# Layer 0's edge loop: one-hots and the attention product on GpSimd, one weighting operation of 328 columns, one operation for the gates

## The chip, the cores and the metric

The kernel runs on one NeuronCore of a Trainium2 chip. Its time is the device time of one execution in microseconds (us); the figure that counts is the median of the runs. In the text the engines have the profile's names: PE (TensorE matmuls), PEld (its weight loads), DVE (VectorE), ACT (ScalarE), POOL (GpSimd), SP (the queue that starts most DMAs).

## The reference, cut to what matters

The program is four layers of graph network, each with a residual and a layer norm. The change touches only the edge loop of layer 0, an attention layer over 100,000 edges that are sorted by destination:

```python
m1_s, m1_v = _cg_tp(msg_s, msg_v, y0, y1, w1...)     # first product, from gathered rows
a = (m1_s @ W_alpha).reshape(e, H, AS_)              # H = 4 heads, AS_ = 16
a = jnp.where(a > 0, a, 0.2 * a)
a = jnp.sum(a * alpha_dot, axis=-1, keepdims=True)   # one logit per edge and head
ex = jnp.exp(a - amax[dst])                          # amax: the largest logit of a destination
den = jax.ops.segment_sum(ex, dst, num_segments=n)
alpha = ex / (den[dst] + 1e-16)
val_v = val_v * jax.nn.sigmoid(val_s @ Wg)[..., None]
m2_s, m2_v = _cg_tp(val_s, val_v, y0, y1, w2...)     # second product
h = ...                                              # 4 heads x (16 scalars + 24 vector parts)
agg = jax.ops.segment_sum(alpha * h, dst, num_segments=n)
```

The kernel sums `ex * h` and `ex` together, so each head has 41 columns, 40 of `h` and one of `ex`, and divides later. It keeps a running maximum for a block of 128 destinations and rescales the sums when that maximum grows.

## The kernel before, in words

The edges are bucketed by blocks of 128 destination nodes. A tile is 256 edges, two groups `g` of 128 edges on the partitions, all of one block; there are 440 tiles. `layer0_edges` is a software pipeline of five stages that is written out by hand: `pipeline` (L1510) calls one `step` for each engine, with the tiles `a` (newest), `b`, `c`, `d`, `e` (oldest), one tile apart. Every engine does its part of all five tiles in a step, in the order in which its `step` is written, and semaphores hold each operation until its inputs are there and its output buffer is free. Four steps make one turn of the hardware loop. Nothing reorders the work: an engine that waits holds everything that is written behind it.

The steps that the text follows, with their lines:

- PE, in its order: L1716 sums tile `e` through its one-hots; L1696 transposes `d`'s second product (eight transposes, "the turn of d"); L1724 spreads the new maxima of `d` to its edges; L1732 and L1734 transpose `a`'s edge features and one-hots; L1743 and L1746 make `h` of `d`; L1696 transposes `b`'s first product ("the turn of b"); L1757 fetches `a`'s destination rows; L1761 makes `a`'s radial weights; L1768 and L1771 make logits and values of `b`; L1705 transposes the masked logits of `c`.
- DVE, in its order: `message` of `b` (L1789); `highest` of `d` (L1832, needs L1705 of the step before); `maxima` of `d` (L1839, L1841, the copy L1845); `one_hot` of `a` (two of L1853); `distances` of `d` (L1795, needs PE L1724); `product_vector` of `b` (L832 to L865, needs GpSimd's part at L850); `logits` of `c` (L1801 the larger of x and 0.2 x, L1804 the product with the attention vector, L1808 the sum); `gates` of `c` (two of L1813); `keep` of `e` (L1867, L1871); `weigh` of `d` (two of L1881 and the copy L1884); `product_vector` of `c` (L834 to L858); `spread` of `c` (four of L1825, needs ACT L1652, and PE L1705 waits for it).
- ACT ends its step with the tile `b` whose values PE L1771 has just made: L1668 (tanh), L1672 (0.2 x), L1678 and L1680, which signals `squashed`. Before that it copies the turned products (L1621), writes six products for each of `b` and `c` (L812; the turn of `b` on PE waits for the first), and L1652.
- POOL: its part of `b`'s product (L800, L801, L803; five operations after `message`), two gathers of `a`'s source rows (L1585), its part of `c`'s product (after `gates`), and in the first 98 of 110 turns two scatters of another table (L1572).

DVE begins a step with two register loads of the block numbers of `d` and `e` (`block_of`, L1525).

Of the kernel before, what the change touches and what calls it, by code (L numbers as in the profile page):

```python
# [11 lines left out]
P = 128  # L12
G = 2
# [51 lines left out]
def build(nc, ins, out, N, E, CH):  # L65
# [8 lines left out]
    with ctx:  # L74
# [23 lines left out]
        def sig4(name, per=1, steps=0):  # L98
            return sig(name, per, steps, 4)
# [1347 lines left out]
        def layer0_edges(L):  # L1447
# [25 lines left out]
            gated = sig4("gated_e", 1, NP)  # L1473
            leak = sig4("leak", 3, NP)
            xm_ready = sig4("xm_ready", 1, NP)
# [11 lines left out]
            kept = sig4("kept", 1, NP)  # L1487
            zeroed_acc = mark("sums_zeroed", 1)
            src_rows_in = [sem(f"src_rows_in{h}") for h in range(2)]
# [37 lines left out]
            with nc.Block() as block:  # L1527
# [37 lines left out]
                def _(po):  # L1565
# [24 lines left out]
                    def part(i, u, sv, ready, used, slot, pooled):  # L1590
# [25 lines left out]
                def _(ac):  # L1616
# [6 lines left out]
                    def step(at):  # L1623
# [24 lines left out]
                        if c:  # L1648
                            ac.wait_ge(minus_ready.h, minus_ready.done(*c))
                            ac.wait_ge(leak.h, leak.done(*c))  # L1650
                            for h in range(4):
# [129 lines left out]
                def _(ve):  # L1781
                    nc.vector.memset(ACC[:, 0:8200], 0.0)
                    nc.vector.memset(ACC[:, 8200:8200 + NBX * 4], -NEG).then_inc(zeroed_acc.h, 1)
                    ve.wait_ge(zeroed_acc.h, zeroed_acc.at(1))

# [6 lines left out]
                    def distances(i, u):  # L1792
# [3 lines left out]
                                                ALU.subtract).then_inc(dlt_ready.h, 1)  # L1796

                    def logits(i, u):

                        ve.wait_ge(squashed.h, squashed.done(i, u))  # L1800
                        nc.vector.tensor_tensor(la[:, :, :], pVv[:, :, 0:64], lk[:, :, :], ALU.max)\  # L1801
                            .then_inc(leak.h, 1)
                        ve.wait_ge(leak.h, leak.done(i, u, 1))
                        nc.vector.tensor_tensor(la2[:, :, :], la[:, :, :],  # L1804
                                                W["ad"][:, :].unsqueeze(1).to_broadcast([P, G, 64]), ALU.mult)\
                            .then_inc(leak.h, 1)
                        ve.wait_ge(leak.h, leak.done(i, u, 2))
                        nc.vector.reduce_sum(a4[:, u % 2], la2[:, :, :].rearrange("p g (h d) -> p g h d", h=4), AX.X)\  # L1808
                            .then_inc(leak.h, 1)

                    def gates(i, u):
                        for g in range(G):
                            last = nc.vector.tensor_tensor(  # L1813
                                vsv[:, u % 2, g, 64:160].rearrange("p (i c) -> p i c", i=3),
                                pVv[:, g, 160:256].rearrange("p (i c) -> p i c", i=3),
                                th2[:, g, 64:96].unsqueeze(1).to_broadcast([P, 3, 32]), ALU.mult)
                        last.then_inc(gated.h, 1)

                    def spread(i, u):

                        ve.wait_ge(xm0_ready.h, xm0_ready.done(i, u))
                        ve.wait_ge(leak.h, leak.done(i, u, 3))
# [12 lines left out]
                    def maxima(i, u, block):  # L1835
# [5 lines left out]
                        nc.vector.tensor_tensor(mdiff[:, u % 2, :], mrow, mnew[:, u % 2, :], ALU.subtract)\  # L1841
                            .then_inc(mnew_ready.h, 1)
                        ve.wait_ge(mnew_ready.h, mnew_ready.done(i, u))
                        ve.sem_inc(ve_tick, 1)
                        nc.vector.tensor_copy(mrow, mnew[:, u % 2, :])  # L1845

                    def one_hot(i, u):
                        s4 = u % 4
                        ve.wait_ge(rec_in[s4].h, rec_in[s4].at(i * 32 + 32))

                        ve.wait_ge(summed.h, summed.free(i, u, 4))
                        for g in range(G):
                            last = nc.vector.tensor_scalar(oh[:, s4, g, :], iota1[:, :], rec[:, s4, g, 0:1], None,  # L1853
                                                           ALU.is_equal)
                        last.then_inc(oh_ready.h, 1)

# [16 lines left out]
                    def weigh(i, u):  # L1873
# [4 lines left out]
                        ve.wait_ge(summed.h, summed.free(i, u))  # L1878
                        for g in range(G):
                            hv = hw[:, s2, g, :].rearrange("p (h f) -> p h f", h=4)  # L1880
                            nc.vector.tensor_tensor(  # L1881
                                hv[:, :, 0:40], pHv[:, g, :].rearrange("p (h f) -> p h f", h=4),
                                pex[:, s2, g, :].unsqueeze(2).to_broadcast([P, 4, 40]), ALU.mult)
                        last = nc.vector.tensor_copy(  # L1884
                            hw[:, s2].rearrange("p g (h f) -> p g h f", h=4)[:, :, :, 40], pex[:, s2])
                        last.then_inc(hw_ready.h, 1)

                    def step(at):
# [3 lines left out]
                        if e:  # L1892
                            block_e = block_of(ve, *e)
# [24 lines left out]
                        if d:  # L1918
                            weigh(*d)
                        if c:  # L1920
                            i, u = c
# [4 lines left out]
                            spread(*c)  # L1926

                    pipeline(ve, step)
                    ve.wait_ge(kept.h, kept.done(QP - 1, 3))

# [56 lines left out]
```

## Time and profile before

| what | value |
|---|---|
| median of 3 runs | 12827.53 us (12801.49 to 12836.38) |
| the profiled execution: its own time | 12837.27 us |
| its span in the trace | 12835.6 us |
| mean granted TensorE clock | 0.845 |
| busy in the span | PE 80%, PEld 56%, DVE 71%, ACT 55%, POOL 50% |
| layer 0's edge loop | about 1590 to 6865 us of the span |

The whole span holds stages with different limits, so the busy shares of the page say little about the loop; the views below are cut to the loop. In a timeline row the first number is the start, the second how long the group of equal instructions took, and the bracket at the end says how long the engine had been idle and what released it. A group `x8` is eight instructions in one row. Granted clock 1.00 is 2.4 GHz, 0.50 is 1.2 GHz.

### The profile page before, as it was taken

What the parts mean: (1) busy time and instruction counts of PE and PEld (TensorE: products, weight loads), DVE (VectorE), ACT (ScalarE), POOL (GpSimd) and SP (SyncE); (2) the same over time, 40 slices, a digit from 0 to 9 for tenths busy, and PEclk for the clock granted to TensorE, in tenths of its full rate; (3) what the DMA queues carried; (4) which work ended last, traced back from release to release, by engine and by line L of the source; (5) the groups of instructions that cost most, each with busy time, mean ns of one, the idle gap of its engine ahead of it and who ended that gap; (6) DMA issues with size and microseconds to landing.
All of it is one profiled execution on the core that took longest, in us unless ns stands there. A gap on an engine that the chain in (4) does not pass through costs nothing. (4 is left out here: it accounts for less than half of the span.)

```text
span 12835.6 us, 246808 instructions
## 1 busy us (share of the span) xinstructions
PE 10277.7 (80%) x47382; PEld 7223.7 (56%) x47383; DVE 9156.7 (71%) x32304; ACT 7099.4 (55%) x26304; POOL 6379.2 (50%) x9502
## 2 busy tenths in 40 slices
PE   4421399999999999999998888889788889788887
PEld 2111277777777777777777444447333337444446
DVE  6711188888888888888885899981555553888993
ACT  0001166666666666666664555553666663666763
POOL 0676555555555555555541555550445550455550
PEclk9855588888888888888886999995999995899995
DMA  6433211111111111111111333340222231333341
GB/s 247 58 65 68 55 29 28 29 28 28 28 28 29 28 29 28 29 28 28 23 16 27 79 85 85 84 80 14 49 50 51 51 52 21 75 83 84 86 84 24
DMA packets 1770222, 672.72 MB, mean 52 GB/s; under 512 B 1583055, under 2 KB 1649035, under 8 KB 1770123
## 3 DMA queue, kind: packets, MB, share of 16 engines
q0 software_dynamic: 219136, 411.56, 13.0%
q1 hardware_dynamic: 1543930, 255.98, 12.0%
q10 hardware_dynamic: 7056, 4.02, 0.1%
q8 instruction: 43, 0.70, 0.0%
q14 instruction: 57, 0.46, 0.0%
HBM read 504.60 MB, written 162.14 MB: 52 GB/s over the span
## 5 line engine op out<-in xcount | busy, mean ns | idle before, releaser
L962 POOL DMA_INDIRECT shared<-table,rec x2640 | 2565.1, 972 | 2805.5 <-issue 1098.1
L1044 PE MATMUL bank<-tp,oh 128*128 128x480 f32 (+1 forms) x5280 | 2429.4, 556 | 6.6 <-DVE tp L1121 4.5
L996 ACT ACTIVATE tp<-tp,rec 128x64 f32<-128x64 f32 x7920 | 2029.6, 335 | 196.5 <-DVE tp L1092 122.7
L1036 PE MATMUL bank<-w_fc,hT 128*128 128x448 f32 x2640 | 1381.7, 606 | 739.6 <-ACT hT L980 493.5
L1621 ACT ACTIVATE shared<-bank 128x512 f32<-128x512 f32 x1760 | 1002.7, 596 | 1291.0 <-PE bank L1696 1275.2
L1696 PE MATMUL bank<-ident,tp 128*128 128x128 f32 x7040 | 1267.1, 341 | 304.4 <-ACT tp L812 303.2
L1044 PEld LDWEIGHTS bank<-tp,oh 128*128 128x128 f32 x5280 | 930.6, 197 | 869.8 <-issue 856.9
L1696 PEld LDWEIGHTS bank<-ident,tp 128*128 128x128 f32 x7040 | 1113.4, 183 | 350.4 <-ACT tp L812 340.2
L1092 DVE TENSOR_TENSOR tp<-bank,shared 128x256 f32<-128x256 f32 x1320 | 560.7, 425 | 998.9 <-PE bank L1044 678.9
L781 POOL DMA_INDIRECT rec_dst<-ACC x784 | 813.2, 1037 | 605.1 <-issue 576.7
L1585 POOL DMA_INDIRECT gat<-table,rec x880 | 869.4, 988 | 284.2 <-issue 188.2
L980 ACT ACTIVATE hT<-bank 128x128 f32<-128x128 f32 x1320 | 366.5, 278 | 1154.4 <-PE bank L1030 647.1
L1572 POOL DMA_INDIRECT rec_src<-ACC x784 | 872.8, 1113 | 196.6 <-issue 195.0
L1036 PEld LDWEIGHTS bank<-w_fc,hT 128*128 128x128 f32 x2640 | 401.5, 192 | 988.1 <-issue 822.0
L800 POOL TENSOR_TENSOR t_cr<-vsv,rec 128x64 f32<-128x64 f32 x880 | 241.5, 296 | 1366.5 <-DVE vsv L1813 1365.8
L1030 PEld LDWEIGHTS bank<-efT,w_fc 128*128 128x128 f32 (+1 forms) x2640 | 459.8, 190 | 800.2 <-ACT efT L975 478.7
L1132 DVE TENSOR_TENSOR ACC<-ACC,bank 128x480 f32 (+1 forms) x1320 | 811.3, 615 | 4.8 <-PE bank L1044 4.6
L526 PE MATMUL bank<-ACC,ident 128*128 128x512 f32 (+1 forms) x816 | 356.7, 579 | 460.0 <-DVE ACC L467 225.0
L1099 DVE TENSOR_TENSOR shared<-shared,rec 128x288 f32<-128x288 f32 x1760 | 722.2, 452 | 0.0
L1746 PE MATMUL bank<-w_vvlin,shared 128*128 128x32 f32 x5280 | 710.0, 271 | 0.0
L1771 PEld LDWEIGHTS bank<-w_val,shared 128*128 128x128 f32 x5280 | 684.2, 192 | 0.0
L812 ACT ACTIVATE tp<-vsv,rec 128x64 f32<-128x64 f32 x2640 | 672.9, 336 | 0.0
(255 smaller groups left out, 23760.3 us busy)
## 6 DMA issues: line engine op xcount, KB each, us to landing
shared<-table,rec POOLq DMA_INDIRECT x2640
rec_dst<-tp SPq DMA_DIRECT2D x44, 900.0 KB, 23.6
ACC<-in_attrs SPq DMA_DIRECT2D x56, 623.0 KB
rec_src<-tp SPq DMA_DIRECT2D x44, 730.0 KB, 19.8
efr<-rec_src SPq DMA_DIRECT2D x440, 64.0 KB
efr<-rec_dst SPq DMA_DIRECT2D x440, 64.0 KB
ACC<-in_attrs SPq DMA_DIRECT2D x196, 130.0 KB
rec<-rec_dst SPq DMA_DIRECT2D x1320, 10.0 KB
```

The source lines that it names most:

```text
L781: nc.gpsimd.indirect_dma_start(out=rec_dst[:, :], out_offset=IOff(ap=stage_i[:, u, c, 0:1], axis=0), in_=stage[:, u, c, 1:RD + 1], in_offs ...
L962: nc.gpsimd.indirect_dma_start(out=gatx[:, u, g, 0:L.row], out_offset=None, in_=tables[L.n][:, :], in_offset=IOff(ap=rec[:, u, g, L.idx:L. ...
L996: done = nc.scalar.activation(t[:, g, lo:lo + 64], t[:, g, 0:64], ACT.Copy, scale=rec[:, u, g, L.y + k:L.y + k + 1])
L1036: nc.tensor.matmul(pW[u % 2][:, 0:448], hT[:, u % 2, :], fc2[:, :], start=True, stop=True)\
L1044: done = nc.tensor.matmul(pS[u % 2][:, 0:TW], oh[:, u, g, :], tp[:, u % 2, g, 64:64 + TW], start=g == 0, stop=g == G - 1)
L1099: done = nc.vector.tensor_tensor(vy[:, g], ranges(row[:, g, 64:65], [[32, 3], [32, 3], [1, 32]]), ranges(rec[:, u, g, L.y:L.y + 1], [[2, 3 ...
L1132: nc.vector.tensor_tensor(row, row, pS[u % 2][:, 0:TW], ALU.add).then_inc(kept.h, 1)
L1572: nc.gpsimd.indirect_dma_start(out=rec_src[:, :], out_offset=IOff(ap=srow_i[:, h, c, RS:RS + 1], axis=0), in_=srow[:, h, c, 0:RS], in_offs ...
L1585: nc.gpsimd.indirect_dma_start(out=gat[:, s4, g, :], out_offset=None, in_=tables[0][:, :], in_offset=IOff(ap=rec[:, s4, g, 1:2].bitcast(i3 ...
L1621: nc.scalar.activation(into[:, g, :], pT[g][:, :], ACT.Copy).then_inc(copied_.h, 1)
L1696: last = nc.tensor.transpose(pT[g][:, 128 * k:128 * k + 128], tp[:, slot, g, lo:lo + 128], ident[:, :])
L1746: last = nc.tensor.matmul(hd[:, :, 16 + 8 * k:24 + 8 * k], mT2[:, g, 128 * k + 128:128 * k + 256], W["vvlin0"][:, :], start=True, stop=True)
```

## The change

The added `one_hot` and `along_dot` and the first `step` of the diff are GpSimd's, the rest is DVE's. DVE loses the one-hots and the attention product to GpSimd. `logits` is cut in two: `bend` (the larger of x and 0.2 x) moves up to the place behind `message`, GpSimd multiplies, and `logits` keeps only the sum. `weigh` becomes one operation over 328 columns: the PSUM tile of `h` has a 41st column for each head that is set to one before the loop, so the copy of `ex` falls away. The gates of both groups become one operation. The copy of the maximum (`held`) moves behind `weigh`. In three steps of four DVE takes `e`'s block number over from the step before instead of loading it.

```diff
-            pH, pG, pS = BK[7][:, 0:320], BK[7][:, 320:328], BK[7][:, 328:492]
+            pH, pG, pS = BK[7][:, 0:328], BK[7][:, 328:336], BK[7][:, 336:500]
...
+                    def one_hot(i, u):
+                        s4 = u % 4
+                        po.wait_ge(rec_in[s4].h, rec_in[s4].at(i * 32 + 32))
+                        po.sem_inc(pool_tick, 1)
+                        po.wait_ge(summed.h, summed.free(i, u, 4))
+                        po.sem_inc(pool_tick, 1)
+                        for g in range(G):
+                            last = nc.gpsimd.tensor_scalar(oh[:, s4, g, :], iota1[:, :], rec[:, s4, g, 0:1], None,
+                                                           ALU.is_equal)
+                        last.then_inc(oh_ready.h, 1)
+
+                    def along_dot(i, u):
+                        po.wait_ge(leak.h, leak.done(i, u))
+                        po.sem_inc(pool_tick, 1)
+                        po.wait_ge(logit_ready.h, logit_ready.free(i, u, 1))
+                        po.sem_inc(pool_tick, 1)
+                        nc.gpsimd.tensor_tensor(la2[:, :, :], la[:, :, :],
+                                                W["ad"][:, :].unsqueeze(1).to_broadcast([P, G, 64]), ALU.mult)\
+                            .then_inc(dotted.h, 1)
+
                     def step(at):
                         a, b, c, d, e = at
+                        if c:
+                            along_dot(*c)
+                        if a:
+                            one_hot(*a)
                         if b:
                             part(*b, msg[:, b[1] % 2], msg_ready, tp1_ready, 0, pooled1)
...
+                nc.vector.memset(pH, 1.0).then_inc(zeroed_acc.h, 1)
...
-                    def logits(i, u):
+                    def bend(i, u):
                         ve.wait_ge(squashed.h, squashed.done(i, u))
+                        ve.wait_ge(dotted.h, dotted.free(i, u, 1))
                         nc.vector.tensor_tensor(la[:, :, :], pVv[:, :, 0:64], lk[:, :, :], ALU.max)\
                             .then_inc(leak.h, 1)
-                        ve.wait_ge(leak.h, leak.done(i, u, 1))
-                        nc.vector.tensor_tensor(la2[:, :, :], la[:, :, :],
-                                                W["ad"][:, :].unsqueeze(1).to_broadcast([P, G, 64]), ALU.mult)\
-                            .then_inc(leak.h, 1)
-                        ve.wait_ge(leak.h, leak.done(i, u, 2))
+
+                    def logits(i, u):
+
+                        ve.wait_ge(dotted.h, dotted.done(i, u))
                         nc.vector.reduce_sum(a4[:, u % 2], la2[:, :, :].rearrange("p g (h d) -> p g h d", h=4), AX.X)\
...
                     def gates(i, u):
...
+                        ve.wait_ge(squashed.h, squashed.done(i, u))
+                        nc.vector.tensor_tensor(
+                            vsv[:, u % 2, :, 64:160].rearrange("p g (i c) -> p g i c", i=3),
+                            pVv[:, :, 160:256].rearrange("p g (i c) -> p g i c", i=3),
+                            th2[:, :, 64:96].unsqueeze(2).to_broadcast([P, G, 3, 32]), ALU.mult)\
+                            .then_inc(gated.h, 1)
...
+                        last = nc.vector.tensor_tensor(
+                            hw[:, s2].rearrange("p g (h f) -> p g h f", h=4),
+                            pH.rearrange("p (g h f) -> p g h f", g=G, h=4),
+                            pex[:, s2].unsqueeze(3).to_broadcast([P, G, 4, 41]), ALU.mult)
...
                         if b:
                             message(*b)
+                        if c:
+                            bend(*c)
                         if d:
                             highest(*d)
                             maxima(*d, block_d)
-                        if a:
-                            one_hot(*a)
...
                         if d:
                             weigh(*d)
+                            held(*d, block_d)
```

The order of the instructions at three places of a step in the middle of the loop, before and with the change.

The head of a step on DVE, before: `msg` is `message` of `b`, `tm` to `ACC` are the maxima of `d`, `oh` the one-hots of `a`, `dlt` the distances of `d`, `t_sv` begins `b`'s product.

```order
L1789 TENSOR_TENSOR msg<-gat,bank 128x320 [waits gat_in0,dst_ready]
L1832 TENSOR_REDUCE tm<-bank 128x4 [waits xm_t]
L1839 ISA [waits top]
L1839 TENSOR_TENSOR mnew<-ACC,tm 128x4
L1841 TENSOR_TENSOR mdiff<-ACC,mnew 128x4 [waits m_step]
L1845 COPY ACC<-mnew 128x4 [waits mnew_ready]
L1853 TENSOR_SCALAR oh<-iota,rec 128x128 [waits summed,rec_in1]
L1853 TENSOR_SCALAR oh<-iota,rec 128x128
L1795 TENSOR_TENSOR dlt<-a,bank 128x8 [waits mg_ready]
```

The same place with the change:

```order
L1817 TENSOR_TENSOR msg<-gat,bank 128x320 [waits gat_in0]
L1830 TENSOR_TENSOR la<-bank,lk 128x128 [waits dotted,squashed]
L1860 TENSOR_REDUCE tm<-bank 128x4 [waits xm_t]
L1867 ISA [waits top]
L1867 TENSOR_TENSOR mnew<-ACC,tm 128x4
L1869 TENSOR_TENSOR mdiff<-ACC,mnew 128x4 [waits m_step]
L1823 TENSOR_TENSOR dlt<-a,bank 128x8 [waits mg_ready]
```

The copy of the maximum and both one-hots have left, and the larger of x and 0.2 x (`la`) now stands between `message` and the reduction, with a wait for `squashed`.

The middle of a step on DVE, between the two products, before:

```order
L1801 TENSOR_TENSOR la<-bank,lk 128x128 [waits squashed]
L1803 REGISTER_ALU
L1804 TENSOR_TENSOR la<-la,w_ad 128x128 [waits leak]
L1807 REGISTER_ALU
L1808 TENSOR_REDUCE a<-la 128x8 [waits leak]
L1813 TENSOR_TENSOR vsv<-bank,th 128x96 x2
L1867 ISA [waits h_ready,kept,msc_ready]
L1867 TENSOR_TENSOR ACC<-ACC,msc 128x164
L1871 TENSOR_TENSOR ACC<-ACC,bank 128x164 [waits summed,scaled]
L1881 TENSOR_TENSOR hw<-bank,pex 128x4x40 [waits summed,pex_ready,h_ready]
L1881 TENSOR_TENSOR hw<-bank,pex 128x4x40
L1884 COPY hw<-pex 128x8
```

And with the change:

```order
L1836 TENSOR_REDUCE a<-la 128x8 [waits dotted]
L1841 TENSOR_TENSOR vsv<-bank,th 128x2x96 [waits squashed]
L1887 ISA [waits h_ready,kept,msc_ready]
L1887 TENSOR_TENSOR ACC<-ACC,msc 128x164
L1891 TENSOR_TENSOR ACC<-ACC,bank 128x164 [waits summed,scaled]
L1899 TENSOR_TENSOR hw<-bank,pex 128x328 [waits summed,pex_ready,h_ready]
L1875 COPY ACC<-mnew 128x4 [waits mnew_ready]
```

Nine operations have become six, and the sum of the logits waits for GpSimd (`dotted`).

The head of a step on POOL with the change (before, it began at L800 and had neither `la` nor `oh`):

```order
L1617 TENSOR_TENSOR la<-la,w_ad 128x128 [waits leak,logit_ready]
L1608 TENSOR_SCALAR oh<-iota,rec 128x128 [waits rec_in1,summed]
L1608 TENSOR_SCALAR oh<-iota,rec 128x128
L1593 REGISTER_ALU
L800 TENSOR_TENSOR t_cr<-msg,rec 128x64 [waits msg_ready,tp_ready]
L800 TENSOR_TENSOR t_cr<-msg,rec 128x64
L801 TENSOR_TENSOR t_cr<-msg,rec 128x2x32
L803 TENSOR_TENSOR t_dot<-msg,rec 128x96 x2
L1587 DMA gat<-table,rec 128x160 [waits rec_in1,msg_ready]
L1587 DMA gat<-table,rec 128x160
```

The two new waits (`leak` from DVE, `summed` from PE) stand in front of GpSimd's part of `b`'s product and in front of the gathers.

## Rows read from the trace of the kernel before

**Rows 1.** The page: the span.

```profile
span 12835.6 us, 246808 instructions
```

**Rows 2.** By stretch: length; busy us (instructions) of PE, PEld, DVE, ACT, POOL; granted clock.

```profile
1700.00:6400.00 4700.00, 4283.66 (x27152) 3740.13 (x27150) 3952.63 (x16131) 3214.76 (x11411) 2751.28 (x5486) 0.86 0.15 28
6400.00:6830.00 430.00, 393.22 (x2484) 343.47 (x2484) 364.32 (x1477) 294.23 (x1044) 173.46 (x432) 0.86 0.13 16
...
4010.80:4014.10 3.30, 3.04 (x13) 2.74 (x13) 3.20 (x15) 1.66 (x4) 1.53 (x6) 0.50 0.00 0
...
4017.70:4020.90 3.20, 2.43 (x22) 2.11 (x20) 2.58 (x10) 1.35 (x4) 2.47 (x7) 1.00 0.48 66
...
4027.90:4031.20 3.30, 2.96 (x13) 2.92 (x14) 2.12 (x8) 0.83 (x4) 2.59 (x7) 0.50 0.20 31
```

**Rows 3.** Waits of PE, 2000 to 5000 us: total us, times, longest.

```profile
PE bank L1696 <- ACT tp L812: 173.3, 251, 0.8
PE bank L1705 <- DVE shared L1825: 46.2, 123, 0.4
PE bank L1732 <- DVE oh L1853: 22.0, 61, 0.4
```

**Rows 4.** Timeline, 4011 to 4024 us: one step of the first kind.

```profile
4011.06 1.94 PE L1696 MATMUL bank<-ident,tp 128*128 128x128 f32 x8 [0.79 <-ACT tp L812]
...
4016.93 0.64 PE L1705 MATMUL bank<-ident,shared 128*128 128x128 f32 x4
...
4017.71 0.26 ACT L1680 ACTIVATE th<-th 128x64 f32<-128x64 f32 x1
4017.78 0.69 DVE L1832 TENSOR_REDUCE tm<-bank 128x4 f32<-128x512 f32 x1 [0.16 <-PE bank L1705]
...
4018.74 0.35 DVE L1839 TENSOR_TENSOR mnew<-ACC,tm 128x4 f32<-128x4 f32 x1 [0.27 <-DVE tm L1832]
...
4019.45 0.61 PE L1724 MATMUL bank<-mnew,shared 128*128 128x4 f32 x4 [0.46 <-DVE mdiff L1841]
...
4020.16 0.16 DVE L1795 TENSOR_TENSOR dlt<-a,bank 128x8 f32<-128x8 f32 x1
```

**Rows 5.** Timeline, 4023 to 4036 us: the step behind it, of the second kind.

```profile
4023.12 1.06 PE L1696 MATMUL bank<-ident,tp 128*128 128x128 f32 x8 [0.54 <-ACT tp L812]
...
4027.05 1.13 DVE L1825 SCALAR_TENSOR_TENSOR shared<-shared,a 128x128 f32<-128x128 f32 x4
...
4028.24 1.11 PE L1705 MATMUL bank<-ident,shared 128*128 128x128 f32 x4 [0.38 <-DVE shared L1825]
...
4028.48 0.26 ACT L1680 ACTIVATE th<-th 128x64 f32<-128x64 f32 x1
...
4031.61 0.51 PE L1724 MATMUL bank<-mnew,shared 128*128 128x4 f32 x4
...
4032.16 0.16 DVE L1795 TENSOR_TENSOR dlt<-a,bank 128x8 f32<-128x8 f32 x1 [0.63 <-PE bank L1724]
...
4035.13 1.09 PE L1696 MATMUL bank<-ident,tp 128*128 128x128 f32 x4 [0.79 <-ACT tp L812]
```

**Rows 6.** Line L834 on DVE, 2000 to 5000 us: duration ns min/median/max.

```profile
L834 DVE TENSOR_TENSOR t_cr<-msg,rec x252: 215/215/217, 2001.5 to 4999.8; 128x64 f32<-128x64 f32 x126
L834 DVE TENSOR_TENSOR t_cr<-vsv,rec x251: 211/417/422, 2006.1 to 4992.8; 128x64 f32<-128x64 f32 x126
```

**Rows 7.** Groups by line, 2000 to 5000 us: busy us, mean ns, idle before.

```profile
L803 POOL TENSOR_TENSOR t_dot<-msg,rec 128x96 f32<-128x96 f32 x502 | 163.2, 344 | 0.0
...
L800 POOL TENSOR_TENSOR t_cr<-vsv,rec 128x64 f32<-128x64 f32 x502 | 137.6, 296 | 772.7 <-DVE vsv L1813 772.7
L1853 DVE TENSOR_SCALAR oh<-iota,rec 128x128 f32<-128x128 f32 x504 | 137.2, 314 | 2.7
...
L1789 DVE TENSOR_TENSOR msg<-gat,bank 128x320 f32<-128x320 f32 x251 | 122.5, 488 | 128.0 <-issue 128.0
...
L1804 DVE TENSOR_TENSOR la<-la,w_ad 128x128 f32<-128x128 f32 x251 | 73.3, 292 | 8.7
```

More of the change, by code:

```diff
@@ L1473, in layer0_edges @@
             gated = sig4("gated_e", 1, NP)
-            leak = sig4("leak", 3, NP)
+            leak = sig4("leak", 1, NP)
+            dotted = sig4("dotted", 1, NP)
+            logit_ready = sig4("logit_ready", 1, NP)
             xm_ready = sig4("xm_ready", 1, NP)
@@ L1487, in layer0_edges @@
             kept = sig4("kept", 1, NP)
-            zeroed_acc = mark("sums_zeroed", 1)
+            zeroed_acc = mark("sums_zeroed", 2)
             src_rows_in = [sem(f"src_rows_in{h}") for h in range(2)]
@@ L1796, in distances @@
                                                 ALU.subtract).then_inc(dlt_ready.h, 1)
-                    def logits(i, u):
+                    def bend(i, u):
                         ve.wait_ge(squashed.h, squashed.done(i, u))
+                        ve.wait_ge(dotted.h, dotted.free(i, u, 1))
                         nc.vector.tensor_tensor(la[:, :, :], pVv[:, :, 0:64], lk[:, :, :], ALU.max)\
                             .then_inc(leak.h, 1)
-                        ve.wait_ge(leak.h, leak.done(i, u, 1))
-                        nc.vector.tensor_tensor(la2[:, :, :], la[:, :, :],
-                                                W["ad"][:, :].unsqueeze(1).to_broadcast([P, G, 64]), ALU.mult)\
-                            .then_inc(leak.h, 1)
-                        ve.wait_ge(leak.h, leak.done(i, u, 2))
+                    def logits(i, u):
+                        ve.wait_ge(dotted.h, dotted.done(i, u))
                         nc.vector.reduce_sum(a4[:, u % 2], la2[:, :, :].rearrange("p g (h d) -> p g h d", h=4), AX.X)\
-                            .then_inc(leak.h, 1)
+                            .then_inc(logit_ready.h, 1)
                     def gates(i, u):
[L1812 to L1817, printed above, removed]
+                        ve.wait_ge(squashed.h, squashed.done(i, u))
[4 more added lines that the diff above has]
+                            .then_inc(gated.h, 1)
                     def spread(i, u):
                         ve.wait_ge(xm0_ready.h, xm0_ready.done(i, u))
-                        ve.wait_ge(leak.h, leak.done(i, u, 3))
+                        ve.wait_ge(logit_ready.h, logit_ready.done(i, u))
                         ve.wait_ge(xm_t.h, xm_t.free(i, u, 1))
@@ L1842, in maxima, with held @@
                             .then_inc(mnew_ready.h, 1)
+                    def held(i, u, block):
                         ve.wait_ge(mnew_ready.h, mnew_ready.done(i, u))
                         ve.sem_inc(ve_tick, 1)
[L1845 to L1855, printed above, removed]
+                        nc.vector.tensor_copy(flat(M[:, block, :]), mnew[:, u % 2, :])
                     def keep(i, u, block, d):
@@ L1878, in weigh @@
                         ve.wait_ge(summed.h, summed.free(i, u))
[L1879 to L1885, printed above, removed]
+                        last = nc.vector.tensor_tensor(
+                            hw[:, s2].rearrange("p g (h f) -> p g h f", h=4),
+                            pH.rearrange("p (g h f) -> p g h f", g=G, h=4),
+                            pex[:, s2].unsqueeze(3).to_broadcast([P, G, 4, 41]), ALU.mult)
                         last.then_inc(hw_ready.h, 1)
@@ L1892, in step @@
                         if e:
-                            block_e = block_of(ve, *e)
+                            block_e = last_block[0] if last_block else block_of(ve, *e)
+                        last_block[:] = [block_d] if d and d[1] % 4 else []
                         if b:
                             message(*b)
+                        if c:
+                            bend(*c)
                         if d:
@@ L1926, in step @@
                             spread(*c)
+                    last_block = []
                     pipeline(ve, step)
```

4 lines of the change are left out of this document (2 added, 2 removed).

## The prediction

> **What bounds the kernel now.** The busy shares of the whole span decide nothing here, so I read in this order: the loop by stretches, PE's waits, then the timeline of two neighbouring steps. In the groups by line L1804 runs 251 times in 3000 us [rows 7], so a step takes 3000 / 251 = 11.95 us; 440 steps are 5259 us, 41% of the span [rows 1]. The stretches show PE busy 4284 of 4700 us, DVE 3953 and POOL 2751 [rows 2]: no engine is full, so a chain across engines sets the step, and an operation taken from DVE pays only where it stands on that chain.
>
> The timeline shows the chain. PE turns b's first product and then works on without a gap to L1705, which turns the masked logits; DVE reduces them (L1832), makes the maxima, PE spreads them (L1724), DVE takes the distances (L1795) and makes b's product, and PE turns b again. In the first kind of step that runs from 4011.06 to 4023.12, 12.06 us [rows 4, 5], in the second from 4023.12 to 4035.13, 12.01 us [rows 5]. The kinds alternate, and differ in who is late:
>
> - First kind: L1705 ends at 4017.57, the reduction starts 0.21 us later, L1724 starts at 4019.45 after a wait of 0.46 for the maxima and ends at 4020.06, and L1795 follows at 4020.16 [rows 4]. DVE's head of the step is on the chain.
> - Second kind: L1705 has waited 0.38 us for DVE's `spread` (4027.05 + 1.13 = 4028.18) and takes 1.11 instead of 0.64; L1724 starts only at 4031.61, and L1795 waits 0.63 for it [rows 5]. PE is on the chain there, because it works at a granted clock of 0.50 (1.2 GHz); so does the turn of b at 4011.06, which takes 1.94 where the other takes 1.06 [rows 2, 4, 5].
>
> PE waits 173.3 us in 251 turns of b (0.69 each; the product of DVE and ACT's L812 come last there), 46.2 us in 123 at L1705 for the spread (0.38, every other step) and 22.0 us in 61 for the one-hots [rows 3].
>
> One more thing is in the stretches. Without the scatters POOL's busy share falls from 2751 / 4700 = 0.59 to 173 / 430 = 0.40, yet PE runs 27152 / 4700 = 5.777 and 2484 / 430 = 5.777 instructions per us, at clock 0.86 both times [rows 2]. The alternating pattern of fast and slow clock holds its pace against a change on another engine.
>
> **The change, part by part**, per pair of steps (220 pairs).
>
> 1. The one-hots (two of 0.314 us [rows 7]) and the copy of the maximum leave the place between the maxima and the distances. In the first kind they run while PE does L1724, and L1795 starts 0.10 after L1724's end; in the second L1795 waits 0.63 for L1724 anyway [rows 4, 5]. Worth 0; cover: L1724. PE's wait for the one-hots is off the chain, since PE waits 0.5 to 0.8 us before the turn of b that follows [rows 3, 5]. 0.
> 2. `bend` is a new wait at the head of DVE's step, and reduction, maxima and distances queue behind it. It needs `squashed`, the end of ACT's L1680: 4017.97 in the first kind [rows 4]. Some 0.1 us to start (as L1795 behind L1724) and 0.29 for 128 columns (L1804's [rows 7]) put its end at 4018.36, where the reduction now starts at 4017.78: +0.4 to +0.6 us, I take **+0.5**. In the second kind `squashed` comes at 4028.74 [rows 5], `bend` ends by 4029.2, and PE's own work up to 4031.61 covers it: 0.
> 3. DVE's middle loses the larger-of, the product (0.29 each) and the copy of `ex`; `weigh` becomes one operation like L1789 (320 columns, 0.488 [rows 7]). The spread comes some 0.6 us earlier. That is worth exactly the wait that it causes: **-0.38** in the second kind; in the first L1705 does not wait. The merged gates and the spared block load lie in the same stretch: 0 beyond this.
> 4. GpSimd gets three operations of 128 columns. The trace has none of that size; L800 (64 columns) takes 0.296 and L803 (96 columns) 0.344 [rows 7], so 0.39 if the 0.048 for 32 columns goes on, 0.59 if 128 columns cost two L800. I take 0.39, nearest to L803: 1.2 us and two waits more at the head of POOL's step. POOL has the room (it idles 772.7 / 251 = 3.1 us a step for `gates` [rows 7]), and the gathers that are pushed back are needed only a step later. The logits' sum stands behind b's product, 4 us after `bend`, so `dotted` costs DVE nothing.
> 5. But GpSimd's part of b's product, which now runs beside the reduction and the maxima, moves onto b's product on DVE. L834 reads two SBUF tensors; it takes 0.215 always where POOL is not multiplying (msg form), and mostly 0.417 where it is (vsv form) [rows 6]. b's product opens with two such operations (L834, L835): 0 to +0.40 a step, and the maxima may win back up to 0.19 in the first kind (L1839 took 0.35 [rows 4] where the unhindered one is near 0.16, L1795's time). I take +0.2 a step, **+0.4**.
>
> The Trainium skill, "GPSIMD Engine Reference", section 8, says that GpSimd shares its SBUF interfaces with VectorE and contends with DVE instructions that have two SBUF inputs; the two forms of L834 agree with it. Section 4.1 puts two-input elementwise work on GpSimd at about twice VectorE's time; by that the attention product would take an estimated 0.58 us instead of 0.39, and the sum would shift towards the second rival.
>
> 6. What the pattern gives back. In the second kind DVE arrives 0.63 us before PE, so PE's delay at 0.50 clock, not DVE, sets the end. A step that comes later into the slow stretch has less of its work in it. Bounds: 0, and 0.63, the whole wait [rows 5]. The equal pace with and without scatters [rows 2] speaks for a large share; I take **-0.4**.
>
> Sum per pair: +0.5 - 0.38 + 0.4 - 0.4 = +0.12; times 220 = +26 us. Against the profiled execution, 12837 us, that is 12863; the median of the runs lies 10 us below it, so the forecast is **12850 us**, no difference that can be told (0.3%, 38 us, is about what a measurement of this kernel can tell). With all lower ends (+0.4 - 0.38 - 0.19 - 0.63) the pair gains 0.80, -176 us; with all upper ends (+0.6 - 0.38 + 0.8) it loses 1.02, +224 us.
>
> **The rivals.**
>
> - *One slow stretch fewer, faster.* If PE, no longer held at L1705, loses one of the pair's two stretches at 0.50, the turn of b takes 1.06 instead of 1.94 (-0.88 [rows 4, 5]): with the sum, 0.12 - 0.88 = -0.76 a pair, -167 us, 12660 us. For: both slow stretches lie on the chain. Against: no row shows what makes the clock fall, and `bend` makes PE wait longer before L1724. If only the 0.38 is won and `bend` is absorbed, it is 12744.
> - *GpSimd on top of b's product, slower.* Place: L834 and L835 at the opening of b's product; price 0.40 a step; it decides as soon as GpSimd's part of b ends after that product has begun (about 4020.9 in the first kind: 4018.4 for `bend`, 0.3 to start, 1.2 for the three operations, 1.5 for the part give 4021.4, so it is past that point by my own numbers). With half of what the pattern gives back: +0.5 - 0.38 + 0.8 - 0.2 = +0.72, +158 us, 12985 us. For: rows 6; against: the margin is half a microsecond, and the maxima win some of it back.
> - *DVE was the bound.* Then its lost 1.0 us a step would be 440 us, 12390 us. Against: DVE itself waits 0.63 in every second step [rows 5]. One in thirty.
> - *The change does not do what it says*: only if GpSimd were so slow that DVE waits for `dotted`; it would have to need 4 us for one product.
>
> **How the numbers follow.** Forecast (within 0.3%) 0.35; faster 0.32, nearly all of it the first rival in part or whole; slower 0.33, the second rival. No case is much likelier than another, because three terms of 0.4 us nearly cancel and 0.17 us a pair is already 0.3%. The forecast's own range is 12789 to 12866. The range reaches to the first rival whole (12640, a little under 12660) and past the second (13000); beyond them I leave about 2 in 10, for DVE as the bound and for GpSimd operations much dearer than L803.
>
> **What would show it.** Right: DVE's reduction starts about 0.5 us later behind L1705 in steps at full clock, with `bend` waiting for L1680; L1705 no longer waits for the spread; L834 of b's product rises from 0.215 towards 0.417; the step stays near 11.95 us. Wrong: a mean granted clock in the loop clearly over or under 0.86 (first rival, or its opposite); POOL's one-hots over 0.6 us each, with PE's transposes of them late; or b's product waiting at L850 for GpSimd.

## The result and the profile after

| | before | changed |
|---|---|---|
| median (range) of 8 runs each, same chip | 12817.06 us (12801.49 to 12848.94) | 13677.33 us (13651.31 to 13689.06) |
| ratio, 95% interval | 1 | 1.0666 [1.0652, 1.0681] |
| span and mean granted clock of the profiled execution | 12835.6 us, 0.845 | 13654.2 us, 0.792 |

The change makes the kernel 6.7% slower, 860 us; forecast was 12850 us, with a range up to 13000. It is the opposite of the first rival: the mean granted clock in the loop falls.

The page of the changed kernel: the span, the busy times, and the granted clock in 40 slices (the loop is the run of sevens).

```profile
span 13654.2 us, 244953 instructions
...
PE 11017.8 (81%) x47382; PEld 7832.3 (57%) x47383; DVE 8702.3 (64%) x29665; ACT 7102.0 (52%) x26304; POOL 7155.0 (52%) x10822
...
PEclk9755577777777777777777689999599997799996
```

And the busy times of the kernel before:

```profile
PE 10277.7 (80%) x47382; PEld 7223.7 (56%) x47383; DVE 9156.7 (71%) x32304; ACT 7099.4 (55%) x26304; POOL 6379.2 (50%) x9502
```

DVE has 454 us less to do than before and PE, with the same number of instructions, 740 us more. The same 3000 us of the loop by stretch, first of before, then of the changed kernel (columns as in [rows 2]):

```profile
2000.00:5000.00 3000.00, 2734.25 (x17333) 2387.28 (x17333) 2521.17 (x10297) 2052.13 (x7282) 1771.46 (x3516) 0.86 0.16 29
```

```profile
2000.00:5000.00 3000.00, 2723.65 (x14839) 2352.51 (x14837) 1942.01 (x7529) 1759.44 (x6239) 1894.71 (x3658) 0.73 0.13 24
...
4003.40:4013.40 10.00, 10.00 (x38) 8.27 (x37) 4.92 (x19) 4.65 (x17) 4.67 (x9) 0.50 0.09 18
4018.60:4028.20 9.60, 9.60 (x37) 7.94 (x36) 4.64 (x16) 4.93 (x17) 3.69 (x7) 0.50 0.19 29
4049.00:4060.00 11.00, 9.96 (x66) 8.51 (x64) 8.42 (x34) 8.06 (x29) 8.28 (x18) 0.90 0.19 30
```

PE has 69 instructions a step in both, so before 251 steps lie in the 3000 us and now 215: 11.95 and 13.95 us a step. The 2.00 us more, times 440, are 880 us, which is all of the loss. PE is busy 2734.25 / 251 = 10.89 us a step before and 2723.65 / 215 = 12.67 now, and idle 1.06 and 1.29. So **1.78 of the 2.00 us are the same 69 instructions taking longer**, and 0.23 are more waiting. With two levels, 1.00 and 0.50, a mean of 0.86 means 28% of the time at 0.50 and 0.73 means 54%. The low stretches of [rows 2] last about 3 us, and so do all 251 that the trace of before has in these 3000 us. Of the 198 of the changed kernel 76 do; the other 122 last 10 to 14 us, as the two shown here.

Groups by line, 2000 to 5000 us, of the changed kernel (two POOL lines, two of `b`'s product on DVE, two of PE):

```profile
L1608 POOL TENSOR_SCALAR oh<-iota,rec 128x128 f32<-128x128 f32 x430 | 259.4, 610 | 30.6 <-PE bank L1743 26.0
...
L1617 POOL TENSOR_TENSOR la<-la,w_ad 128x128 f32<-128x128 f32 x215 | 96.7, 450 | 810.9 <-DVE la L1830 810.9
...
L835 DVE TENSOR_TENSOR t_cr<-msg,rec 128x128 f32<-128x128 f32 x215 | 88.9, 413 | 0.0
...
L834 DVE TENSOR_TENSOR t_cr<-msg,rec 128x64 f32<-128x64 f32 x215 | 65.9, 306 | 0.0
...
L1798 PE MATMUL bank<-w_val,shared 128*128 128x32 f32 x2580 | 464.0, 328 | 0.0
...
L1788 PE MATMUL bank<-w_rbf,efT 32*128 32x448 f32 x432 | 328.5, 852 | 0.0
```

And before: L835 of `b`'s product, then the values and the radial weights, now L1798 and L1788:

```profile
L835 DVE TENSOR_TENSOR t_cr<-msg,rec 128x128 f32<-128x128 f32 x252 | 73.0, 290 | 0.0
...
L1771 PE MATMUL bank<-w_val,shared 128*128 128x32 f32 x3012 | 377.9, 262 | 0.0
...
L1761 PE MATMUL bank<-w_rbf,efT 32*128 32x448 f32 x502 | 263.6, 604 | 0.0
```

The radial weights go from 604 to 852 ns, the values from 262 to 328. On POOL a one-hot takes 610 ns and the product 450. Waits over the same time:

```profile
POOL la L1617 <- DVE la L1830: 810.9, 215, 5.6
...
DVE la L1830 <- ACT th L1707: 598.0, 215, 4.3
...
DVE dlt L1823 <- PE bank L1751: 241.7, 215, 2.0
...
PE bank L1723 <- ACT tp L812: 185.8, 192, 1.1
PE bank L1751 <- DVE mdiff L1869: 65.2, 93, 1.2
...
PE bank L1759 <- POOL oh L1608: 7.2, 26, 0.3
```

Against [rows 3]: the spread's wait is gone, the one-hots' wait is down to 7.2 us, the turn of b waits 0.97 us where it waits instead of 0.69, and the maxima (L1751) are a wait of 0.70 in 93 steps, where the same view of before has 2.0 us in all for them. `bend` waits 2.8 us a step for ACT; in the step shown next most of that is because PE is late with the values that ACT needs first. DVE does not wait for GpSimd's product (`dotted`) at all.

The timeline shows both halves of it. A step at the low clock, from one turn of b to the next, 15.06 us (columns as in [rows 4]):

```profile
4002.46 1.31 PE L1723 MATMUL bank<-ident,tp 128*128 128x128 f32 x8 [1.08 <-ACT tp L812]
...
4004.83 1.86 PE L1788 MATMUL bank<-w_rbf,efT 32*128 32x448 f32 x2
...
4007.32 1.33 PE L1798 MATMUL bank<-w_val,shared 128*128 128x32 f32 x6
...
4011.08 0.26 ACT L1707 ACTIVATE th<-th 128x64 f32<-128x64 f32 x1
...
4017.52 1.94 PE L1723 MATMUL bank<-ident,tp 128*128 128x128 f32 x8 [1.11 <-ACT tp L812]
```

And the end of the values and the head of a step at the high clock:

```profile
4052.47 0.75 PE L1798 MATMUL bank<-w_val,shared 128*128 128x32 f32 x6
...
4053.06 0.64 PE L1732 MATMUL bank<-ident,shared 128*128 128x128 f32 x4
...
4054.23 0.26 ACT L1707 ACTIVATE th<-th 128x64 f32<-128x64 f32 x1
4054.51 0.29 DVE L1830 TENSOR_TENSOR la<-bank,lk 128x128 f32<-128x128 f32 x1 [1.37 <-ACT th L1707]
4054.72 0.68 DVE L1860 TENSOR_REDUCE tm<-bank 128x4 f32<-128x512 f32 x1
...
4056.14 0.61 PE L1751 MATMUL bank<-mnew,shared 128*128 128x4 f32 x4 [1.02 <-DVE mdiff L1869]
```

At the high clock the reduction starts 1.02 us behind the end of L1732 where [rows 4] has 0.21, because `bend` stands in front of it and waits for L1707; PE then waits 1.02 us for the maxima. In the low step PE waits 1.08 us in front of the turn of b, the clock falls within that turn (1.31 us for eight, where 1.06 is the time at the high clock and 1.94 at the low one [rows 4, 5]), and the small matmuls that follow take longer: 1.33 us for six of the values (L1798) against 0.75.

### The profile page after: what moved, and what is told of

It is laid out like the page before. It is cut to its first block and busy times, and to the rows that moved or that the text cites. A ratio compares the mean times of both kernels' runs of the same rounds, so it can differ in the third digit from the quotient of the medians.

```text
span 13654.2 us, 244953 instructions
## 1 busy us (share of the span) xinstructions
PE 11017.8 (81%) x47382; PEld 7832.3 (57%) x47383; DVE 8702.3 (64%) x29665; ACT 7102.0 (52%) x26304; POOL 7155.0 (52%) x10822
## 5 line engine op out<-in xcount | busy, mean ns | idle before, releaser
L1723 PE MATMUL bank<-ident,tp 128*128 128x128 f32 x7040 | 1310.5, 348 | 417.2 <-ACT tp L812 387.8
L1617 POOL TENSOR_TENSOR la<-la,w_ad 128x128 f32<-128x128 f32 x440 | 198.2, 451 | 1782.4 <-DVE la L1830 1782.4
L1798 PEld LDWEIGHTS bank<-w_val,shared 128*128 128x128 f32 x5280 | 1018.5, 272 | 0.0
L1798 PE MATMUL bank<-w_val,shared 128*128 128x32 f32 x5280 | 946.5, 327 | 0.0
L1830 DVE TENSOR_TENSOR la<-bank,lk 128x128 f32<-128x128 f32 x440 | 128.3, 292 | 1220.0 <-ACT th L1707 1220.0
```

Of the source, the lines that this page charges most:

```text
L1723: last = nc.tensor.transpose(pT[g][:, 128 * k:128 * k + 128], tp[:, slot, g, lo:lo + 128], ident[:, :])
L1798: last = nc.tensor.matmul(pV[:, 256 * g + 160 + 32 * k:256 * g + 192 + 32 * k], mT1[:, g, 128 * k + 128:128 * k + 256], W["val0"][:, :], s ...
```

## The experiments

Three explanations were put against each other. **W**: the wait of `bend` at DVE's head lengthens the chain. **G**: GpSimd is too slow for what it was given, or collides with DVE. **C**: a longer wait of PE brings more time at the low clock, which costs more than the wait. In the kernels called filled, PE transposes the identity six times (in e11 and e13 twelve times) into a PSUM bank that is free then, right in front of the turn of b, where it otherwise waits. The results of these transposes are not used.

Each ratio is to runs of the kernel before on the same chip. Three chips were used, where its medians were 12792 us (e1 to e4), 12800 (e5 to e9) and 12705 (e10 to e13), so times from different chips are compared by ratio. The clock is that of 2000 to 5000 us.

| kernel | median us | ratio [95%] | clock |
|---|---|---|---|
| e1 `bend` alone | 13021.22 | 1.0171 [1.0143, 1.0198] | 0.84 |
| e2 one-hots alone | 13163.77 | 1.0291 [1.0258, 1.0324] | 0.80 |
| e3 changed, `bend` behind the maxima | 13950.82 | 1.0898 [1.0868, 1.0928] | 0.71 |
| e4 changed, filled | 12863.52 | 1.0047 [1.0013, 1.0080] | 0.91 |
| e5 merges alone | 12792.26 | 0.9998 [0.9986, 1.0010] | 0.86 |
| e6 before, filled | 12669.92 | 0.9915 [0.9898, 0.9931] | 0.92 |
| e8 one-hots alone, filled | 12601.01 | 0.9854 [0.9838, 0.9871] | 0.94 |
| e9 `bend` alone, filled | 12791.58 | 0.9986 [0.9966, 1.0006] | 0.92 |
| e10 one-hots and merges, filled | 12497.06 | 0.9821 [0.9799, 0.9844] | 0.94 |
| e11 the same, twelve | 12517.72 | 0.9852 [0.9829, 0.9875] | 0.94 |
| e12 changed, one-hots back on DVE | 13182.25 | 1.0361 [1.0339, 1.0383] | 0.79 |
| e13 changed, twelve | 12864.03 | 1.0109 [1.0086, 1.0132] | 0.92 |

**e1, `bend` alone.** The kernel before, with the larger of x and 0.2 x at the head; product and sum stay on DVE in `logits`.

```diff
                         if b:
                             message(*b)
+                        if c:
+                            bend(*c)
                         if d:
                             highest(*d)
```

> The kernel before, with one thing of the change: the larger of x and 0.2 x (bend) moved to the place behind message; product and sum of the logits, one-hots, weighting and gates stay on VectorE as they were. Theory W (the wait for squashed at the head of VectorE's step lengthens the chain by 0.5 to 0.8 us a step, and the granted clock falls with it): 13300 to 13700 us, clock of the loop under 0.80, bend waiting for ACT in most steps. Theory G (GpSimd's one-hots and product collide with b's product on VectorE and come late): nothing of that is in here, 12750 to 12950 us, clock 0.86.

1.71%, 229 us to its own before.

```profile
2000.00:5000.00 3000.00, 2703.39 (x16597) 2333.08 (x16597) 2374.65 (x9872) 1967.70 (x6980) 1685.02 (x3369) 0.84 0.15 27
```

16597 / 69.05 = 240 steps: 12.48 us each, of which PE is idle 1.23, 0.17 more than before. `bend` has a price, but only a quarter of the loss. The time lies between the ranges of W and G, and neither is borne out.

**e2, the one-hots alone.** The kernel before, with the change's `one_hot` on POOL in front of its part of `b`, and DVE's taken out.

```diff
 (POOL)                 a, b, c, d, e = at
+                        if a:
+                            one_hot(*a)
                         if b:
                             part(*b, msg[:, b[1] % 2], msg_ready, tp1_ready, 0, pooled1)
 (DVE)                      maxima(*d, block_d)
-                        if a:
-                            one_hot(*a)
```

> The kernel before, with the one-hots alone moved to GpSimd, in front of its part of b's product; the attention product stays on VectorE. Theory G: 13100 to 13600 us, L834 of b's product at 0.4 us and transposes of the one-hots waiting for GpSimd. Theory W: the wait is not in here; at most the collision of 0.3 us a step, 12750 to 12950 us, clock near 0.86.

2.91%, 371 us; the clock is 0.80. GpSimd's one-hots take 614 ns each here, and L834 of `b`'s product 281 instead of 215 ns, L835 409 instead of 290; but PE waits for the one-hots for no more than 0.3 us in all.

```profile
L835 DVE TENSOR_TENSOR t_cr<-msg,rec 128x128 f32<-128x128 f32 x234 | 95.8, 409 | 0.0
...
L834 DVE TENSOR_TENSOR t_cr<-msg,rec 128x64 f32<-128x64 f32 x234 | 65.7, 281 | 0.0
```

```profile
PE bank L1710 <- ACT tp L812: 211.7, 218, 1.1
...
PE bank L1746 <- POOL oh L1606: 0.3, 2, 0.2
```

The turn of b (here L1710) waits 0.97 us instead of 0.69. The direct cost of the collision is (66 + 119) / 1000 = 0.19 us a step, and the step has grown by 0.87 (234 of L834 in 3000 us: 12.82 us a step). The time is in G's range, but its signs are only half there: a part of the collision, and no late one-hots.

**e3, `bend` behind the maxima.** The changed kernel; POOL's order is left, product first.

```diff
-                        if c:
-                            bend(*c)
                         if d:
                             highest(*d)
                             maxima(*d, block_d)
+                        if c:
+                            bend(*c)
```

> The changed kernel, with bend moved from ahead of the reduction of the logits to behind the maxima, where VectorE waits for PE anyway; everything else as changed. Theory W: most of the loss goes, 12700 to 12950 us, clock of the loop back to 0.85 or more. Theory G: GpSimd's work is all there (its product even later), 13400 us or more.

Slower still, 8.98%. It did not take the wait away but moved it to POOL, where the one-hots stand behind the product that needs `bend`:

```profile
PE bank L1759 <- POOL oh L1608: 225.9, 206, 1.5
```

PE now waits 1.1 us a step for the one-hots, and the clock is the lowest of all, 0.71. As a test of W it failed, since it made another wait. The time fits G's range as well as C (another wait of PE of about the same length, and the low clock with it), so it decides nothing between these two.

**e4, the changed kernel, filled.**

```diff
+                        for _ in range(6 if b else 0):
+                            nc.tensor.transpose(pT[1][:, 0:128], ident[:, :], ident[:, :])
                         if b:
                             product_turned(*b, 0, tp1_ready, axes1, t1, t2c, d)
```

> The changed kernel with six more transposes on PE in each step, of the identity into a PSUM bank that the turn of b overwrites, placed right before the turn of b, where PE waits 1.1 us at the end of the chain; they compute nothing that is used. Theory C (most of the loss is PE at 1.2 GHz, because PE waits more; the longer chain itself is 0.8 us a step, 350 us): the granted clock of the loop rises to 0.85 or more and the time falls to 13000 to 13250 us. Rival (the chain alone is the loss, the low clock lies beside it): 13650 to 13850 us, the added transposes cost something or nothing.

From 1.0666 to 1.0047: six transposes more a step and some 800 us less, below even the range given for C. Stretch, and the radial weights (852 ns unfilled):

```profile
2000.00:5000.00 3000.00, 2738.55 (x18601) 2371.14 (x18601) 2258.28 (x8681) 2018.54 (x7193) 2190.16 (x4217) 0.91 0.16 28
```

```profile
L1790 PE MATMUL bank<-w_rbf,efT 32*128 32x448 f32 x497 | 264.6, 612 | 0.0
```

PE's largest wait is now for the maxima, held up by `bend`, 0.82 us in nearly every step:

```profile
PE bank L1751 <- DVE mdiff L1871: 193.3, 237, 1.3
```

In all PE is idle as long as before the change, 1.05 us a step (18601 / 75 = 248 steps), at a clock of 0.91 instead of 0.86. So it is not any wait, nor the sum of them, that goes with the low clock. In the 3000 us are 113 low stretches, of which 11 last about 14 us and none of the others more than 7.

**e5, the merges alone.** The kernel before with the weighting of 328 columns, the gates in one operation, `held` and the spared block load, in the form of the change's diff; no `bend`, nothing on POOL.

```diff
-                        for g in range(G):
-                            hv = hw[:, s2, g, :].rearrange("p (h f) -> p h f", h=4)
...
+                        last = nc.vector.tensor_tensor(
+                            hw[:, s2].rearrange("p g (h f) -> p g h f", h=4),
```

> The kernel before with the change's parts that stay on VectorE: one weighting of 328 columns, gates in one operation, the copy of the maximum behind the weighting, one block load less in three steps of four; bend, one-hots and product where they were. If the spread's wait of 0.38 us in every second step is what these buy, -83 us: 12,700 to 12,730. If PE's steadier work also lifts the clock, more: 12,400 to 12,650. Rival (nothing on the chain moves): 12,780 to 12,810.

No difference, as the rival said, with 0.40 us less work a step on DVE (2521.17 before, 2420.05 here, over 251 steps).

```profile
2000.00:5000.00 3000.00, 2769.30 (x17320) 2395.12 (x17319) 2420.05 (x9545) 2051.27 (x7283) 1785.67 (x3516) 0.86 0.16 29
```

```profile
PE bank L1696 <- ACT tp L812: 196.4, 251, 0.8
PE bank L1705 <- issue: 23.8, 104, 0.2
PE bank L1705 <- DVE shared L1826: 4.7, 22, 0.2
```

The wait for the spread is nearly gone (4.7 us, 46.2 in [rows 3]); the turn of b waits 23 us longer, and L1705 has 23.8 us of another kind. PE is idle 35 us less in all, but its matmuls, as many as before, take these 35 us more (2769.30 against 2734.25 us busy) at the same mean clock. The low stretches are as many and as long as before, 250 of about 3 us, and the step is the same: what DVE gained in its middle was absorbed.

**e6, e8, e9: before, one-hots alone and `bend` alone, each with the six transposes of e4** (the same two added lines).

> The kernel before with the same six unused transposes in front of the turn of b. Theory C (PE's waits make the clock fall, and the low clock is on the chain in the kernel before too: 0.86): clock of the loop 0.90 or more and 12,300 to 12,650 us. Rival (the filling matters only where PE waits over a microsecond): 12,770 to 12,850 us.

> The kernel before with the one-hots alone on GpSimd and the six unused transposes. Against e6_before_filled it prices the one-hots on GpSimd with the clock held up: theory C: 100 to 200 us over e6 (0.2 to 0.45 us a step), against 371 us without the filling. Rival (the price is the chain's own): 350 us over e6.

> The kernel before with bend alone at the head of VectorE's step and the six unused transposes. Against e6_before_filled it prices bend's wait with the clock held up: theory C: 80 to 200 us over e6. Rival (the wait costs nothing of its own and only turned the clock): within 40 us of e6.

Even the kernel before gains 0.85% by the fill. The two halves of the change part ways: with the fill the one-hots on GpSimd are a **gain**, 12601.01 against 12669.92, -69 us, where without it they cost 371; `bend` still costs 12791.58 - 12669.92 = 122 us, of 229 without the fill. The collision is still there in e8 (L834 251 ns, L835 425), and GpSimd's 610 ns too. So neither is what makes the one-hots dear without the fill. That fits C, whose own forecast for e8, a loss of 100 to 200 us, had the wrong sign all the same; for e9 (122 us) it held, and for e6 the time is just above its range. L835 and the stretch of e8, where all 99 low stretches last about 3 us:

```profile
L835 DVE TENSOR_TENSOR t_cr<-msg,rec 128x128 f32<-128x128 f32 x260 | 110.6, 425 | 0.0
```

```profile
2000.00:5000.00 3000.00, 2828.20 (x19517) 2416.14 (x19515) 2515.82 (x10145) 2108.61 (x7542) 2162.19 (x4165) 0.94 0.16 30
```

**e10 and e11, the candidate: one-hots on GpSimd, the merges and the fill; `logits` stays whole where it was.** e2 with e5's edits and e4's two lines, in e11 with 12 for 6.

> The kernel before with the one-hots on GpSimd, the change's three merges (328-column weighting, gates in one, the held maxima), and six unused transposes in front of the turn of b; `logits` stays where it was. The candidate that is to beat both kernels. If the merges are absorbed as they were alone (0.9998 of before): the same as the filled one-hots without them, 12600 us within 25. If the step is now set by VectorE's own work, which the merges shorten by some 0.4 us in the weighting and gates: 12420 to 12560.

> The same with twelve unused transposes instead of six. If six had filled the wait and the clock is all but full (0.94), the six more only lie in front of the turn of b: at up to 0.06 us each, 0 to 0.35 us a step, 12600 to 12760 us. If there was wait and clock left (theory C has more to give): below 12560, with a granted clock over 0.95 in the loop.

e10 is the fastest of all, 1.8% faster than before and 7.9% faster than the change (0.9821 / 1.0666). The merges bring at most little: PE's instructions in 3000 us are 19517 in e8 and 19538 here, 0.1% apart, and the intervals of the two ratios (0.9854 and 0.9821) overlap. Six transposes more, in e11, change nothing that can be told (20.7 us between medians, the ranges overlap). What is left of PE's waits in e10, 0.3 us at a time:

```profile
PE bank L1710 <- issue: 65.8, 225, 0.8
PE bank L1719 <- issue: 44.6, 183, 0.3
PE bank L1719 <- DVE shared L1842: 13.7, 59, 0.3
PE bank L1738 <- DVE mdiff L1858: 13.2, 39, 0.4
```

**e12, the changed kernel with the one-hots back on DVE.**

```diff
 (POOL)
-                        if a:
-                            one_hot(*a)
 (DVE)                      maxima(*d, block_d)
+                        if a:
+                            one_hot(*a)
```

> The changed kernel with the one-hots back on VectorE behind the maxima: `bend` at the head, the attention product on GpSimd and the merges stay. By W (the wait of `bend` and what follows) alone: as `bend` alone, 13020 us within 60, clock 0.84. By G (GpSimd's load): the product of 0.45 us in front of b's part costs something too, 13100 to 13300. If the losses only add, after less the one-hots' 371: 13300; if the two moves feed each other through the clock, well under that.

1.0361: `bend` costs 1.71%, the product on GpSimd with the merges beside it another 1.90, and the one-hots the 3.05 up to 1.0666, as much as alone (2.91). Within their intervals the losses add. L834 of `b` takes 216 ns here, so what the product adds is not the collision:

```profile
L834 DVE TENSOR_TENSOR t_cr<-msg,rec 128x64 f32<-128x64 f32 x230 | 49.6, 216 | 0.0
```

```profile
DVE la L1816 <- ACT th L1693: 525.6, 228, 4.2
```

DVE, relieved, stands at `bend` for 2.3 us a step (0.95 in the 198 waits of e1). Which of the two, product or merges, lowers the clock from 0.84 to 0.79 beside `bend` was not tried.

**e13, the changed kernel with twelve.**

> The changed kernel with twelve unused transposes in front of the turn of b instead of six (12864 us, clock 0.91). By C: the clock rises further, 0.92 to 0.96, and the time is 12750 to 12860. If six already filled the 1.1 us wait at the clock they give, the rest only lengthens the step: 12860 to 13000.

1.0109 at clock 0.92, by ratio 0.6% slower than with the six of e4 (1.0047; the intervals do not overlap). Six were enough: more work on PE in the same place raises the clock by 0.01 and costs more than it gives. What e4 has left over the filled kernel before is put down to `bend` and, by elimination, to the product.

## Why the prediction was wrong

**The step that failed is term 6, "what the pattern gives back" (-0.4 a pair, bounds 0 and 0.63).** I took the alternation of the clock as something that absorbs a later arrival. It has the other sign: with the longer waits of PE came longer stretches at 0.50, and 1.78 of the 2.00 us a step are the same instructions taking longer. The pair is 4.00 us longer; less the 0.9 of terms 2 and 5 (term 3 gave nothing, below), the term is, by difference, about +3.1 in the place of -0.4. The evidence that I gave, the equal pace with and without scatters, is of less work on another engine, and the loop does hold its pace against that (e5). It says nothing on an arrival that comes later. The bound "0" was none, as nothing in the trace excluded a loss, and I had named "its opposite" to the first rival only among the signs of being wrong, with no price and no chance.

By the other steps:

1. Term 1, one-hots out of DVE's head, 0: right as far as it goes. PE's wait for them fell. Only with the fill are they worth something, 69 us with the collision already paid (0.31 a pair, e8 against e6).
2. Term 2, `bend`, +0.5 a pair: right in mechanism and, at a held clock, in size. e9 less e6 is 122 us, 0.55 a pair. In the step at the high clock shown above the reduction starts 0.8 us later, not 0.5. Without the fill `bend` costs 229 us, at a clock of 0.84 instead of 0.86.
3. Term 3, the spread's wait, -0.38: the wait vanished as said (e5: 46.2 to 4.7 us), the time did not. A wait that goes is worth something only if nothing else is late next; the turn of b was.
4. Term 4, GpSimd's operations, 0.39 us each: mis-sized. A one-hot takes 0.61 and the product 0.45, together 1.67 instead of 1.17 us. The price for the one-hots is over even my upper 0.59; the product's is 0.06 over my 0.39, and 1.54 times the 0.292 that DVE takes. POOL had the room, as said, and PE hardly waits for it (7.2 us in 3000).
5. Term 5, the collision, +0.2 a step: measured (306 - 215) + (413 - 290) = 214 ns for L834 and L835. The two operations of the maxima win back 71 (225 to 185 and 204 to 173 ns), so some 0.14 a step is left: near.

Terms 2 and 5, which stayed, give +0.9 a pair, 198 us. With the fill on both sides the change costs 1.0047 - 0.9915 = 1.3% (e4, e6), some 170 us. So the sum of the direct costs was near, and the other 690 of 860 us, 3.1 a pair, are those that the fill gives back. That the sum was near is partly luck: with the fill the one-hots and their collision gain 69 us where terms 1 and 5 have a loss of 88, `bend` costs its 122, and some 117 us, by difference, are left for the product on GpSimd, which I had put at 0, or for the parts acting on each other. On the rivals: "GpSimd on top of b's product" had its place right, its price about twice too high (0.40 a step, 0.21 measured) and its total, 12985, far too small. "DVE was the bound" does not fit e5, where 0.40 us less on DVE changed nothing.

What stays open: that the fill acts through the clock is read from the granted clock and the durations of the same matmuls (852 to 612 ns). The fill also shifts the turn of b by as much as the transposes take, and it adds work to PE; no run has the same six transposes at a place where PE does not wait, so filling the wait and these two cannot be taken apart. What makes the clock fall at one moment and not at another is open too, and a wait just ahead is not the whole of it. In the trace of before PE is busy all through this stretch,

```profile
4024.50:4027.80 3.30, 3.30 (x22) 2.42 (x20) 3.27 (x14) 3.26 (x12) 2.80 (x7) 1.00 0.00 0
```

and yet the clock is 0.50 in the next one; behind 4017.70 to 4020.90, where PE is busy for only 2.43 of 3.20 us [rows 2], it stays at 1.00 up to 4027.80.

## What to carry to other kernels

Where the granted clock alternates between its two levels through a loop of small matmuls, a change is not priced by the chain alone: ask of each new wait of PE what the matmuls behind it would cost at 0.50, and keep that case, with its price, among the rivals. Unused transposes in that wait are a cheap test and here a remedy; do it first, since the same move (one-hots to GpSimd) cost 2.9% without and gained 0.5% with it (12601.01 against 12669.92 us). Judge a change by its parts: of this one, `bend` at the head is harmful, the merges are neutral, the one-hots are good once PE's wait is filled, and the product on GpSimd was never tried alone.

## What the runs showed of the hardware that I had not expected

- PE is idle 1.06 us a step at a clock of 0.86 (before), 1.23 at 0.84 (e1) and 1.29 at 0.73 (changed), but also 1.05 at 0.91 (e4) and 0.92 at 0.86 (e5): a small difference in waiting can go with a large one in the clock, and the clock does not follow the sum of the idle time.
- Six unused transposes a step make the kernel before 0.85% faster, though they are 1.0 us of added work on its busiest engine (260.1 us over 256 steps in e6).
- GpSimd compares 128 columns of f32 in 610 ns, where DVE takes 314 [rows 7], and multiplies two tensors of 128 columns in 450, where DVE takes 292. The operation with one tensor is the slower of the two there.
- The same DVE operation (L834, 64 columns) takes 215 ns in one form and mostly 417 in the other in the kernel before [rows 6]; in the changed kernel, where GpSimd works beside `b`'s product too, the first form takes anything from 215 to 463 ns, 306 in the mean.
